# A first tile's quantiser ahead of the next block's norm, and another PSUM bank for a block's last output

**Trace summary.** The page is one execution under the profiler, slowest core; times in us unless marked ns, Lnnn a source line. Parts: engine busy times, 40 slices in busy tenths (PEclk is TensorE's granted clock), DMA queues, the critical chain, the costliest instruction groups (busy, mean ns, idle before and its releaser), DMA issues.

```text
span 2773.1 us, 43212 instructions
## 1 busy us (share of the span) xinstructions
PE 2582.6 (93%) x13826; PEld 2124.6 (77%) x13826; DVE 2191.3 (79%) x3743; ACT 1244.8 (45%) x2356; POOL 1842.3 (66%) x1537
## 2 busy tenths in 40 slices
PE   0799999999999999999999999999999999999999
PEld 0677877777877778777778777778787778777777
DVE  7877887777888777888777888777887777877775
ACT  0543444543445543454543454543454444454432
POOL 1367676667666668666677766677666677766675
PEclk9999999999999999999999999999999999999999
DMA  2000000000000000000000000000000000000000
GB/s 79 3 18 9 11 18 19 18 19 1 18 19 18 19 18 1 18 18 19 18 18 1 18 19 18 19 16 3 18 18 18 18 16 3 18 19 18 18 9 10
DMA packets 41806, 45.13 MB, mean 16 GB/s; under 512 B 3308, under 2 KB 38896, under 8 KB 41584
## 3 DMA queue, kind: packets, MB, share of 16 engines
q1 hardware_dynamic: 39544, 41.63, 4.8%
q10 hardware_dynamic: 2040, 0.54, 0.1%
HBM read 21.19 MB, written 16.78 MB: 14 GB/s over the span
## 4 chain that ended last, share of the span: by engine, by line
PE 64%; issue 16%; DVE 15%; POOL 3%; DMA 1%; SPq 0%; DVEq 0%; ACT 0%; POOLq 0%; ACTq 0%
PE bank L543 14%; PE bank L648 13%; PE bank L533 6%; PE bank L617 5%; PE bank L620 5%; PE bank L657 4%; DVE both L1218 4%; PE bank L627 3%; PE bank L638 3%; DVE xv L1069 3%; PE bank L598 1%; PE bank L653 1%; PE bank L604 1%; PE bank L521 1%; PE bank L561 1%
## 5 line engine op out<-in xcount | busy, mean ns | idle before, releaser
L1218 DVE SCALAR_TENSOR_TENSOR both<-xraw,cw,both 128x512 f32<-128x512 f32 x480 | 424.8, 955 | 40.4 <-issue 37.9
L648 PE MATMUL bank<-wdown_t,ht 128*128 128x256 f32 (+1 forms) x1536 | 386.5, 393 | 9.7 <-DVE u_in L1347 8.9
L648 PEld LDWEIGHTS bank<-wdown_t,ht 128*128 128x128 f32 (+1 forms) x1536 | 272.7, 189 | 99.3 <-issue 69.1
L543 PE MATMUL bank<-wgu_hi,xqt_hi 128*128 128x352 f32 x1024 | 346.7, 339 | 0.0
L543 PE MATMUL bank<-wgu_lo,xqt_hi 128*128 128x352 f32 x1024 | 336.2, 328 | 0.0
L543 PE MATMUL bank<-wgu_hi,xqt_lo 128*128 128x352 f32 x1024 | 335.4, 328 | 0.0
L780 ACT ACTIVATE he<-hv 128x704 bf16<-128x704 f32 x128 | 100.8, 788 | 457.8 <-POOL hv L934 457.8
L846 ACT ACTIVATE ht<-bank 128x512 f32<-128x512 f32 (+2 forms) x384 | 116.4, 379 | 370.1 <-PE bank L638 370.1
L934 POOL TENSOR_TENSOR hv<-hv,hrs 128x704 f32<-128x704 f32 x128 | 177.8, 1389 | 157.0 <-DVE hrs L1244 153.2
L883 POOL TENSOR_TENSOR rstd<-ve,minus_half 128x4 f32<-128x4 f32 x32 | 32.5, 1017 | 359.1 <-DVE ve L1041 359.1
L657 PE MATMUL bank<-wout_t,g 128*128 128x256 f32 x1024 | 252.6, 389 | 0.0
(11 more groups left out here) (180 smaller groups left out, 6621.8 us busy)
## 6 DMA issues: line engine op xcount, KB each, us to landing
u_in<-in_L_attn_u SPq DMA_DIRECT2D x32, 512.0 KB, 3.5
out<-u_in SPq DMA_DIRECT2D x32, 512.0 KB, 3.1
ct<-both SPq DMA_DIRECT2D x32, 128.0 KB, 2.2
arena<-in_L_attn_in_proj_w SPq DMA_DIRECT2D x1, 1152.0 KB
hv<-in_L_ffn_w_down SPq DMA_DIRECT2D x1, 704.0 KB
arena<-in_L_ffn_w_gate SPq DMA_DIRECT2D x1, 640.0 KB
arena<-in_L_ffn_w_up SPq DMA_DIRECT2D x1, 640.0 KB
g<-in_L_attn_out_proj_w SPq DMA_DIRECT2D x1, 512.0 KB
```

The lines of the kernel that those rows point to most:

```text
L543: mm = nc.tensor.matmul(banks[b][:, 0:FH], x[:, k, t * P:(t + 1) * P], wt[:, k, c0:c0 + FH], start=(n == 0), stop=(n == 3 * KT - 1))
L648: nc.tensor.matmul(banks[b][:, DIM:2 * DIM], ht[0:w, t % 2, k, :], wdown_t[0:w, k, :], start=(k == 0), stop=(k == FT - 1))
L1218: dve.scalar_tensor_tensor(out=xc[:, m, :], in0=xraw[:, m, j:j + BLOCK], scalar=cw[:, m, j:j + 1], in1=xc[:, m, :], op0=ALU.mult, op1=ALU. ...
```

**Old kernel.**

- time, median of 3 runs: 2775.2 us (2774.46 to 2785.2)
- the profiled execution: 2774.93 us, span 2773.1 us
- TensorE matmuls (PE): 2582.6 us busy, 93% of the span
- VectorE (DVE): 2191.3 us, 79%
- ScalarE (ACT): 1244.8 us, 45%
- GpSimd (POOL): 1842.3 us, 66%
- chain that ended last: PE 64%, issue 16%, DVE 15%, POOL 3%

**Computes.**

```python
xn = layernorm(x)
# branch 1: state-space scan
v = layernorm(xn, x_norm_w, x_norm_b)          # the second norm
z, xBC, dt_raw = split(v @ l2norm(in_proj_w).T * 256 ** -0.5)   # 512, 640, 4 wide
x_, B, C = split(silu(causal_conv4(xBC)))      # 4 heads of 128, state of 64
dt = softplus(dt_raw + dt_bias)
y = ssd_scan(x_, dt, -exp(A_log), B, C) + D * x_
g = y * silu(z)
mix = (g * rsqrt(mean(g * g) + eps) * rms_w) @ l2norm(out_proj_w).T
# branch 2: feed-forward, fp4() quantises and dequantises blocks of 16
h = silu(fp4(xn) @ fp4(w_gate).T) * (fp4(xn) @ fp4(w_up).T)     # 704 wide
out = x + mix + fp4(h) @ fp4(w_down).T
```

**Patch.** The job list gives the last output of a block the bank that the job `("seg", 2)` uses. On VectorE, `norm_stats` goes behind `scan_operands(0)`, `norm_second` behind `h_to_grid(0)`, and `norm_apply` with its wait into the first tile's turn behind `h_to_grid(1)`, with `x_scales` after it. On GpSimd, `root` goes behind `h_over_scale(at, 0)` and `second_root` behind the first tile's `ce` product. On ScalarE, `h_round(at, 0)` goes ahead of the four `xd` products, and `norm_again` from the first tile's turn to the second's.

```diff
         job("sumsq", TILES - 1)
+        late = next(b for name, b in jobs if name == ("seg", 2))
+        turns.remove(late)
+        turns.insert(0, late)
         job("out", TILES - 1)
...
+                h_round(at, 0)
                 for m in range(ZT):
                     if m == 0:
                         act.wait_ge(*yd_done.at(at.plus(-1)))
                     act.wait_ge(*xc_done.at(at, m + 1))
                     act.activation(xd[:, m, :], xc[:, m, :], ACT.Copy, scale=d_bc[:, m:m + 1]).then_inc(xd_done.sem, 1)
-                h_round(at, 0)
...
                     if t < TILES - 1:
                         gates(at, t + 1)
-                    if t == 0 and more:
+                    if t == 1 and more:
                         act.wait_ge(*bank.filled(at.plus(-1), "next", "u", KT - 1))
                         norm_again(at.plus(1))
...
             def body(at, h, more):
+                h_over_scale(at, 0)
                 if more:
                     root(at.plus(1))
-                h_over_scale(at, 0)
-                if more:
-                    second_root(at.plus(1))
...
                                        ALU.mult).then_inc(ce_done.sem, 1)
+                    if t == 0 and more:
+                        second_root(at.plus(1))
                     if t > 1:
                         rms_root(at, t - 2)
...
                 other_taps(at, groups[1])
-                if more:
-                    norm_stats(nxt, (h + 1) % 2)
...
                 h_make(at, 0)
+                scan_operands(0)
+                if more:
+                    norm_stats(nxt, (h + 1) % 2)
+                h_to_grid(at, 0)
                 if more:
                     norm_second(nxt)
-                scan_operands(0)
-                if more:
-                    dve.wait_ge(*bank.filled(at.plus(-1), "next", "q", KT - 1))
-                    norm_apply(nxt, (h + 1) % 2)
-                h_to_grid(at, 0)
...
-                    if t == 0 and more:
-                        x_scales(nxt)
                     if t < TILES - 1:
                         h_to_grid(at, t + 1)
+                    if t == 0 and more:
+                        dve.wait_ge(*bank.filled(at.plus(-1), "next", "q", KT - 1))
+                        norm_apply(nxt, (h + 1) % 2)
+                        x_scales(nxt)
                     if t == 2 and more:
                         x_to_grid(nxt)
```

**Effect.** The kernel now needs 3.4% more time.

The changed kernel takes 2873.1 us (median of 4 runs, 2870.0 to 2877.3) against 2779.0 us before: a ratio of 1.0335, with a 95% interval of 1.031 to 1.036. It is 94 us slower.

The account below looks back on a forecast made before the run. The prediction took TensorE, busy 93% of the span, to bound the kernel. 19 us from first blocks and 0 from second blocks gave 2775 - 19 = 2756 us; it forecast 2755 us, range 2715 to 2790.

Parts of the forecast that it names:

- Removing the bank's wait: TensorE's wait for the last output's bank: about 1.4 of each 1.84 us goes, but TensorE merely meets VectorE and GpSimd earlier.
- The first tile's quantiser: First block of each sequence: GpSimd's last scaling of the first tile finishes about 1.2 us earlier, 16 x 1.2 = 19 us.
- The second blocks: Carry product about 2 us later, TensorE 1.4 us earlier: a new wait of about 1.6 us eats the bank's gain; counted 0.
- The sum, 2775 - 19: Whole kernel: 19 us gained in first blocks, 0 in second blocks, giving 2756 us.
- The way to slower: Roots hold GpSimd 1.5 us more than reckoned; TensorE waits in all 31 blocks, 2800 us; slower was given 0.17.

**Why the prediction was wrong.**

The kernel was forecast at 2755 us and took 2873 us, slower and outside the range. The main cause of the measured outcome, as far as the runs separate it, is the new place of the next norm's application and scales on VectorE. They now stand between the second and the third tile's activations and lengthen that stretch from 10.8 to 13.7 us in the first block of a sequence and from 10.5 to 15.0 us in the second, while only 1.1 and 2.1 us were gained ahead of it. VectorE reaches the third tile about 2 us late, and what hangs on it (a bank for the first output, the reading of that output, the bank of the fourth tile's scores) is late too. With the application and its scales put back, and with them VectorE's small operations of the second norm and the second norm on ScalarE, the time fell from 2873 to 2825 us, a ratio to before of 1.016 instead of 1.034. That is half of the loss; which of the four moves counts most was not separated.

VectorE's lateness at the third tile does not set the time by itself; when TensorE arrives counts too. With the next norm's first root moved behind GpSimd's first attention product, VectorE reached the third tile after 42.3 and 42.7 us, about as early as with the application put back (42.8 and 42.5). But TensorE came earlier too, waited 45.7 us in all at the scores, and the kernel took 2892 us.

The other 44 us are not separated by these runs. The bank move alone, in the old order, cost some 25 us, but in the new order it saved some 45: without it the kernel took 2919 us. In the second blocks TensorE does not wait for the third tile's activations. There its one wait of over 1 us is 2.12 us at the first tile's scan output, with a lower clock behind it, and the block went from 83.6 to 86.3 us. With the application put back that block still took 85.5 us, and with the bank move alone, without the new order, 85.4.

Point by point:

- **Removing the bank's wait.** Forecast: 1.4 us of each wait of 1.84 us goes, and TensorE only meets VectorE earlier at the first tile. Right: the waits fell from 57.0 to 17.0 us, and with the bank move alone all of it came back in other waits. Not foreseen: in second blocks a stretch of lower clock behind this wait, in which a decay matmul took 0.63 us instead of 0.39, went with it.
- **The first tile's quantiser.** Forecast: GpSimd's last scaling of that tile ends 1.2 us earlier in first blocks, worth 19 us. Counted from the last sum of squares, it ended after 30.9 us instead of 31.1 on average, a gain of 0.2 us. VectorE's rounding ahead of it did end 3.8 us earlier. But GpSimd, in the block shown, stood 1.9 us for the later statistics, then ran the first root (1.59 us beside VectorE's work, 1.02 before), both products and the second root, and only then that scaling.
- **The second blocks.** Forecast: GpSimd's carry product comes 2 us later and TensorE 1.4 us earlier, and a new wait of 1.6 us at the scan output eats the bank's gain, so the sum is 0. The wait came (2.12 us, and also 1.35 us in the first blocks), but its size was near by luck: on average the product came 0.9 us later and TensorE 2.8 us earlier, as the bank's wait and the lower clock behind it were both gone. And it is not 0 that remained: the second blocks went from 83.6 to 86.3 us, some 40 us in all, since a longer stretch of lower clock follows the new wait (their mean grant fell from 0.980 to 0.958).
- **The sum, 2775 - 19.** This is the step that failed. It stopped at the first tile, took a gain there as a gain at the end, and put nothing for what VectorE's moved work does later in the block. Moving work out of one tile's stretch puts it into another's: the third tile's had 2.3 us of slack at the first output (the activations' first product ended at 1477.8, the matmuls that reuse its bank began at 1480.1) and 0.8 us at the scores. In the first blocks shown TensorE came 1.8 us earlier and VectorE 2.2 us later, which made a wait of 1.8 us there, 26.9 us in all, and another of 1.6 us at the scores.
- **The way to slower.** Forecast: the two roots hold GpSimd, TensorE waits for its products in all 31 blocks, 2800 us. These waits came, 52.8 us in 31 times, and the time was still longer. With the first root moved behind GpSimd's first attention product they shrank to 13.7 us, yet the kernel took 2892 us, since TensorE then waited at the scores (45.7 us). So they are part of the loss, in the second blocks above all, but removing them alone does not give it back.
- **The clock was left out.** The forecast priced waits by their length only. Of the 95 us by which the span grew, 46 are waiting and 49 are slower matmuls. After a wait of 1.62 us at the scores the grant averaged 0.59 over 12 us, most of them at 1.2 GHz, and twelve matmuls that had taken 3.05 us together took 4.67. A page of the Trainium skill, "TensorE: Matmul & The Clock Gate", section "What's actually happening", says that the throttled state is the default and that activity releases it; the trace agrees in that the low stretches follow waits, and shows that not every wait is followed by one (grants of 0.83 and 1.00 behind two waits of 1.8 us).

**What to carry to other kernels.**

When work is moved off one wait in an in-order engine, follow it to where it is put down and look up the slack there: 0.2 us gained at the first tile was paid for with 2 us at the third. A new wait of TensorE can cost more than its length: in these kernels the span grew by 1.6 to 2.6 us for each us of waiting added, through the lower clock behind it. Shortening a wait (the bank's, the scan output's) gained nothing here, as the engine waited for still had the same work to do before the next meeting point.

**What the runs showed of the hardware.**

VectorE's smallest operations depend on what GpSimd is doing. The second norm's multiplication of 128x4 values takes 1.21 us in the changed kernel, where GpSimd runs its attention product beside it and the two end within 0.02 us of each other; with the statistics put back, GpSimd is idle at that point and it takes 0.15 us. The two lines, the changed kernel's first:

```profile
1513.35 1.21 DVE L1048 TENSOR_TENSOR ve<-mv,rstd 128x4 f32<-128x4 f32 x1
```

```profile
1518.03 0.15 DVE L1048 TENSOR_TENSOR ve<-mv,rstd 128x4 f32<-128x4 f32 x1
```

The norm's four application operations took 3.06 us in the changed kernel, where GpSimd ran two products beside the first 2.2 us of them. They took 1.38 us with the application put back, where GpSimd ran only its root of 128x4 values beside them:

```profile
1493.48 1.38 DVE L1056 TENSOR_SCALAR xv<-u_in,mv,rstd 128x256 f32<-128x256 f32 x4
```

The Trainium skill, "GPSIMD Engine Reference", section "1. Specifications", says that GpSimd shares its SBUF interfaces with VectorE and that they contend when a VectorE instruction has two SBUF inputs or runs in a two-port mode; these lines agree, by a factor of 8 for the smallest operation.
